# Two items in a trip of the decoder loop, new orders, and the last stage's keys and values made one stage earlier

## The diff under test

The loop takes two bodies in a trip; the registers that hold an item's counts are set once for both. The pieces of all five engines stand in a new order, with some at another offset, some copies on the other of VectorE and ScalarE, and the users of the banks to match. In `front` the units of combined weights come last in each tick from tick 10 on. K and V of the last stage are made in the decoder's last body (n = N + 2) in eight pieces of four batches, K and V in turn, into parts of a tile that holds combined weights of layers done by then.

The diff, cut to its core:

```diff
-        l3(nc, a, sb, sem, banks, t_all, ctxT, ident, l3_weights)
+        l3(nc, a, sb, sem, banks, t_all, ctxT, ident, l3_weights, ahead.l3_kv())
...
+    def l3_kv(self):
+
+        return tuple(self.cq_all[:, 2 * i:2 * i + 2, :].rearrange("p l (b k) -> p (l b) k", k=128) for i in range(2))
...
+        self.made, (self.kT, self.v) = kv is not None, kv or (work.kT, work.v)
...
         if stage == 1:
-            wait(pe, self.k_ready, g)
-            nc.tensor.matmul(self.bank_k[:, 0:bg * SC], w.wk[:, :], ctxT[0:CD, g * bg:(g + 1) * bg, :],
-                             start=True, stop=True).then_inc(self.k_done, 1)
-            wait(pe, self.v_ready, g)
-            for j, b in batches:
-                last = nc.tensor.matmul(self.bank_v[0:SC, j * 128:(j + 1) * 128], ctxT[0:CD, b, :], w.wv[:, :],
-                                        start=True, stop=True)
-            last.then_inc(self.v_done, 1)
-
+            if not self.made:
+                wait(pe, self.k_ready, g)
+                nc.tensor.matmul(self.bank_k[:, 0:bg * SC], w.wk[:, :], ctxT[0:CD, g * bg:(g + 1) * bg, :],
+                                 start=True, stop=True).then_inc(self.k_done, 1)
+                wait(pe, self.v_ready, g)
+                for j, b in batches:
+                    last = nc.tensor.matmul(self.bank_v[0:SC, j * 128:(j + 1) * 128], ctxT[0:CD, b, :], w.wv[:, :],
+                                            start=True, stop=True)
+                last.then_inc(self.v_done, 1)
...
-        if stage == 1:
+        if stage == 1 and not self.made:
...
+        TAIL = l0.STAGES + 4
...
-                    for u in units[:1]:
+                    ahead_of = units[:1] if t < TAIL else units[:0]
+                    for u in ahead_of:
                         cross.tensor_g(pe, u)
...
-                    for u in units[:1]:
+                    for u in ahead_of:
                         cross.tensor_n(pe, u)
...
-                    for u in units:
-                        cross.vector(dve, u)
+                    if t < TAIL:
+                        for u in units:
+                            cross.vector(dve, u)
...
+                    if t >= TAIL:
+                        for u in units:
+                            cross.vector(dve, u)
...
+        kv_banks = banks[0:5]
...
+        s_users = ((0, masked_done[1], 2),
+                    (1, masked_done[3], 2))
...
-            with eng.Fori(4, N - 2) as n:
-                body(n, counts(eng, counters(eng), n))
+            with eng.Fori(4, N - 2, 2) as n:
+                at = counts(eng, counters(eng, 4), n)
+                body(n, at)
+                body(n + 1, {k: at[k + 1] for k in range(-4, 3)})
...
+        turns = {}
...
-            at = {k: eng.alloc_register(f"moves{k}") for k in ks}
+            turns[eng] = turns.get(eng, 0) + 1
+            at = {k: eng.alloc_register(f"moves{k}_{turns[eng]}") for k in ks}
...
-                    moved = moves(pe, n, (-3, -2, 0, 1))
+                    moved = moves(pe, n, (-2, 1))
...
+                    def l3_makes(*units):
+
+                        for u in units:
+                            g, bank = u // 2, kv_banks[u % 5]
+                            if u == 0:
+                                pe.wait_ge(l3_in, l3_weights.COUNT)
+                                pe.wait_ge(masked_done[NG - 1], N)
+                                pe.wait_ge(cmasked_done[NG - 1], N)
+                                pe.wait_ge(oT_ready[1], N)
+                            if u >= 5:
+                                pe.wait_ge(l3_made, u - 4)
+                            if u % 2 == 0:
+                                last = nc.tensor.matmul(bank[:, 0:BG * SC], l3_weights.wk[:, :], ctxT[0:CD, g * BG:(g + 1) * BG, :],
+                                                        start=True, stop=True)
+                            else:
+                                for j in range(BG):
+                                    last = nc.tensor.matmul(bank[0:SC, j * 128:(j + 1) * 128], ctxT[0:CD, g * BG + j, :],
+                                                            l3_weights.wv[:, :], start=True, stop=True)
+                            last.then_inc(l3_done, 1)
...
+                    def l3_takes(*units):
+
+                        for u in units:
+                            gs, bank = slice(u // 2 * BG, (u // 2 + 1) * BG), kv_banks[u % 5]
+                            if u == 0:
+                                dve.wait_ge(l3_in, l3_weights.COUNT)
+                            dve.wait_ge(l3_done, u + 1)
+                            if u % 2 == 0:
+                                nc.vector.tensor_scalar(l3_kT[:, gs, 0:SC], bank[:, 0:BG * SC].rearrange("p (b k) -> p b k", b=BG),
+                                                        l3_weights.bk[:, 0:1], None, ALU.add).then_inc(l3_made, 1)
+                            else:
+                                nc.vector.tensor_tensor(l3_v[0:SC, gs, :], bank[0:SC, :].rearrange("p (b k) -> p b k", b=BG),
+                                                        l3_weights.bv[:, :].unsqueeze(1).to_broadcast([SC, BG, 128]),
+                                                        ALU.add).then_inc(l3_made, 1)
...
+                    if isinstance(n, int) and n == N + 2:
+                        l3_makes(0, 1, 2)
...
+                    if isinstance(n, int) and n == N + 2:
+                        l3_takes(5, 6, 7)
```

More of the change, by code:

```diff
@@ L191, in tensor @@
             pe.wait_ge(self.q_ready, g + 1)
-            pe.wait_ge(self.k_ready, g + 1)
+            if not self.made:
+                pe.wait_ge(self.k_ready, g + 1)
             wait(pe, self.exp_done, bg * g)
             for j, b in batches:
-                last = nc.tensor.matmul(self.bank_s[:, j * SC:(j + 1) * SC], k.qT[:, b, :], k.kT[:, b, 0:SC],
+                last = nc.tensor.matmul(self.bank_s[:, j * SC:(j + 1) * SC], k.qT[:, b, :], self.kT[:, b, 0:SC],
                                         start=True, stop=True)
@@ L205, in tensor @@
             pe.wait_ge(self.pT_ready, g + 1)
-            pe.wait_ge(self.v_ready, g + 1)
+            if not self.made:
+                pe.wait_ge(self.v_ready, g + 1)
             wait(pe, self.att_ready, g)
             for j, b in batches:
-                last = nc.tensor.matmul(self.bank_a[:, j * S:(j + 1) * S], k.v[0:SC, b, :], k.pT[0:SC, b, :],
+                last = nc.tensor.matmul(self.bank_a[:, j * S:(j + 1) * S], self.v[0:SC, b, :], k.pT[0:SC, b, :],
                                         start=True, stop=True)
@@ L611, in _ @@
                             l1.tensor(pe, k - l0.STAGES, g)
-                    for u in units[:1]:
+                    for u in ahead_of:
                         cross.tensor_n(pe, u)
-                    for u in units[1:]:
+                    for u in units[len(ahead_of):]:
                         cross.tensor_g(pe, u)
@@ L783, in decoder @@
         cq_done, cq_ready = ([sem(f"ca_{k}{i}") for i in range(2)] for k in ("q_done", "q_ready"))
+        l3_done, l3_made = sem("l3_kv_done"), sem("l3_kv_made")
+        l3_kT, l3_v = ahead.l3_kv()
         o_done, co_done = sem("sa_o_done"), sem("ca_o_done")
@@ L805, in decoder, with counters @@
         pj = banks[6:8]
[L808 to L818, removed]
+        kv_banks = banks[0:5]
+        s_users = ((0, masked_done[1], 2),
+                    (1, masked_done[3], 2))
+        cs_users = ((1, cmasked_done[3], -1),
+                    (0, cmasked_done[1], 0))
+        pv_users = (("sa_outputs0", oT_ready[0], 1),
+                    ("sa_outputs1", oT_ready[1], 1))
+        cpv_users = (("sa_turn", sa.tnT_ready, 2),
                     ("ca_outputs0", coT_ready[0], -2),
+                    ("ca_turn", ca.tnT_ready, 0),
                     ("ff_turn", ff.tnT_ready, -3),
-                    ("ca_turn", ca.tnT_ready, 0))
-        pj_users = ((("value0", v_ready[0], 1),
-                    ("sa_project", sa_out, 0),
+                    ("ca_outputs1", coT_ready[1], -2))
+        pj_users = ((("sa_project", sa_out, 0),
                     ("query0", q_ready[0], 2),
                     ("key0", k_ready[0], 2),
+                    ("ca_query0", cq_ready[0], 0),
                     ("up", hid_ready, -3),
[L828 to L831, removed]
+                    ("value0", v_ready[0], 2)),
+                    (("ca_project", ca_out, -3),
+                    ("key1", k_ready[1], 2),
                     ("query1", q_ready[1], 2),
-                    ("key1", k_ready[1], 2),
-                    ("down", ff_out, -3)))
+                    ("ca_query1", cq_ready[1], 0),
+                    ("down", ff_out, -3),
+                    ("value1", v_ready[1], 2)))
         def live(n, k):
             return not isinstance(n, int) or 0 <= n + k < N
-        def counters(eng):
-            return {k: eng.alloc_register(f"count{k}") for k in range(-4, 3)}
+        def counters(eng, end=3):
```

(127 more changed lines are left out.)

154 lines of the change are left out of this document (51 added, 103 removed).

## What the kernel has to compute

```python
x = L0(x, ctx)                      # one-head cross-attention over 120 context rows, plus the input
x = L1(x, ctx)                      # attention with the softmax over the tokens, plus the input, then a norm
for l in range(6):                  # the decoder, L2: 16 heads of 64
    tn = norm(x);  x = x + heads(softmax(mask(q(tn) @ k(tn).T)) @ v(tn)) @ sa_ow[l] + sa_ob[l]
    tn = norm(x);  x = x + heads(softmax(mask(q(tn) @ k(ctx).T)) @ v(ctx)) @ ca_ow[l] + ca_ob[l]
    tn = norm(x);  x = x + relu(tn @ w1[l] + b1[l]) @ w2[l] + b2[l]
# L3, the last stage
Q = x @ Wq + bq;  K = ctx @ Wk + bk;  V = ctx @ Wv + bv
out = x + softmax(Q @ K.T * 128 ** -0.5) @ V @ Wo + bo
```

## The kernel as it stood

| what | value |
|---|---|
| time, median of 3 (lowest to highest) | 2205.81 us (2203.39 to 2208.13) |
| the profiled execution's own time | 2210.19 us |
| its span | 2208.4 us |
| mean granted TensorE clock | 0.986 of full |
| PE busy | 2127.5 us, 96% |
| DVE, ACT busy | 1753.1 us and 1754.7 us, 79% each |
| POOL busy | 1431.5 us, 65% |

### Profiler output for the unedited kernel

How to read it: one execution, slowest core, us unless ns; L and a number is a source line. 1 busy time by engine, 2 the same in 40 slices (tenths; PEclk the granted TensorE clock), 3 DMA queues, 4 the chain that set the end, 5 groups by cost and what they waited for, 6 DMA issues and landing times. The chain is left out here.

```text
span 2208.4 us, 95857 instructions
## 1 busy us (share of the span) xinstructions
PE 2127.5 (96%) x31024; PEld 1821.1 (82%) x31024; DVE 1753.1 (79%) x8730; ACT 1754.7 (79%) x7353; POOL 1431.5 (65%) x2634
## 2 busy tenths in 40 slices
PE   6779999999999999999999999999999999999977
PEld 5657888888888888888888888888888888888856
DVE  3548888888888888888888888888888888888844
ACT  2259888888888888888888888888888888888832
POOL 1246677676676676676676676676676676776641
PEclk9999999999999999999999999999999999999987
DMA  7534444545444545444545434545444545444420
GB/s 171 124 88 107 105 97 103 133 115 126 105 94 105 133 113 128 105 92 107 131 110 129 104 92 107 134 111 128 105 93 106 132 115 126 104 95 105 107 67 20
DMA packets 279576, 241.29 MB, mean 109 GB/s; under 512 B 45052, under 2 KB 271460, under 8 KB 279524
## 3 DMA queue, kind: packets, MB, share of 16 engines
q1 hardware_dynamic: 279444, 240.18, 45.7%
q10 hardware_dynamic: 80, 0.49, 0.1%
HBM read 31.89 MB, written 1.05 MB: 15 GB/s over the span
## 5 line engine op out<-in xcount | busy, mean ns | idle before, releaser
L1336 ACT ACTIVATE L_probs<-L_masked,L_least 128x128 f32<-128x128 f32 x1536 | 593.2, 391 | 1.5 <-DVE L_least L1564 1.5
L1336 ACT ACTIVATE L_c_probs<-L_c_masked,L_c_least 128x120 f32<-128x120 f32 x1536 | 584.3, 387 | 3.9 <-DVE L_c_least L1564 3.8
L1457 POOL TENSOR_TENSOR L_probs<-L_probs,L_part 128x512 f32<-128x512 f32 x384 | 395.9, 1042 | 78.1 <-DVE L_part L1583 78.0
L1564 DVE CUSTOM_DVE_ANT_0 L_masked<-bank,L_sa_mask_now 128x128 f32<-128x128 f32 x1536 | 349.3, 284 | 76.0 <-issue 64.1
L1457 POOL TENSOR_TENSOR L_c_probs<-L_c_probs,L_c_part 128x480 f32<-128x480 f32 x384 | 374.3, 997 | 15.2 <-DVE L_c_part L1583 15.2
L1564 DVE CUSTOM_DVE_ANT_0 L_c_masked<-bank,L_ca_mask_now 128x120 f32<-128x120 f32 x1536 | 333.5, 278 | 41.0 <-issue 38.9
L1336 ACT ACTIVATION_READ_ACCUMULATOR L_c_probs<-L_c_masked,L_c_least 128x1 f32 x1536 | 295.7, 193 | 0.0
L1336 ACT ACTIVATION_READ_ACCUMULATOR L_probs<-L_masked,L_least 128x1 f32 x1536 | 294.7, 192 | 0.0
L1596 DVE STREAM_TRANSPOSE L_blocks<-L_probs 128x1024 f32<-128x1024 f32 x192 | 238.3, 1241 | 2.8 <-POOL L_probs L1457 2.8
L1596 DVE STREAM_TRANSPOSE L_c_blocks<-L_c_probs 128x1024 f32<-128x1024 f32 x192 | 238.6, 1243 | 2.4 <-POOL L_c_probs L1457 0.8
L1169 PEld LDWEIGHTS bank<-L_pT,L_v 128*64 128x64 f32 x3072 | 177.2, 137 | 66.3 <-issue 43.7
(11 more groups left out here) (165 smaller groups left out, 4475.9 us busy)
## 6 DMA issues: line engine op xcount, KB each, us to landing
L_pT<-L_blocks SPq DMA_DIRECT2D x768, 128.0 KB, 2.7
L_c_pT<-L_c_blocks SPq DMA_DIRECT2D x768, 128.0 KB, 2.7
comb_q<-in_caqT SPq DMA_DIRECT2D x6, 512.0 KB, 4.5
comb_o<-in_L_xattn_ca_ow SPq DMA_DIRECT2D x6, 512.0 KB, 5.7
L_cq<-L_cq_all SPq DMA_DIRECT2D x12, 256.0 KB, 2.3
L_sa_wo<-in_L_xattn_sa_ow SPq DMA_DIRECT2D x6, 512.0 KB, 3.4
L_co<-L_co_all SPq DMA_DIRECT2D x6, 512.0 KB, 2.9
L_w<-in_L_xattn_ff_w SPq DMA_DIRECT2D x12, 256.0 KB, 3.0
```

The costliest lines, as they stand in the source:

```text
L1336: last = nc.scalar.activation(probs[g // 2][:, g % 2 * GH + j, :, 0:w], masked[g % 2][:, j, :].rearrange("q (b c) -> q b c", b=BLK), ACT.E ...
L1457: nc.gpsimd.tensor_tensor(these, these, over, ALU.mult).then_inc(ready[g], 1)
L1564: last = nc.vector.tensor_tensor_reduce(out=masked[g % 2][:, j, :], in0=bank[j % 2][:, at_ * w:(at_ + 1) * w], in1=mask[:, :], scale=1.0, ...
```

## Measured

Change in run time: -1.0%.

The changed kernel takes 2184.87 us (median of 4, 2182.83 to 2188.06), the kernel before, timed beside it, 2204.60 us. The ratio is 0.9898, with a 95% interval of 0.9877 to 0.9920: faster by 1.0%, about 20 us. All medians are of executions at a granted clock of 0.98 to 0.99; one execution of the new orders with one body in a trip was granted 0.57, took 3555.05 us and is left out.

The account below looks back on a forecast made before the run. The prediction took TensorE to bound the loop and the last stage. Its terms, -4 -8 +2 -1 = -11 us, gave 2195 us, with 2185 to 2207 us expected 8 times in 10.

Parts of the forecast that it names:

- Two bodies in a trip take out half of the trip ends: Decoder loop: 0.11 us lost at each trip end, 45 ends fewer, at most 5 us saved, counted as 4 us.
- The new orders can only take out what little TensorE loses between its matmuls: Decoder loop: TensorE busy 798.6 of 800 us, matmuls unchanged, so reordering only removes small losses or adds waits; no separate size.
- The matmuls of keys and values taken out of the last stage: Last stage: K and V matmuls fill 14.1% of its last 79 us, 11 us; counted as 8 us saved.
- given back in the decoder's last body: Decoder's last body: moved matmuls mostly fill TensorE's idle time, but three last copies after the last addition cost about 2 us.
- The tail of the stages ahead of the decoder: Front, ahead of the decoder: its tail may bring 1 us.
- the drain (from the last item to the last stage) unchanged: Between last item and last stage: left as it is, no term in the sum.
- The way to the other side: Self-attention scores: TensorE waits 0.3 us an item, 29 us over 96, about 2224 us; slower by over 0.2%: chance 0.15.

## Looking back

### Why the prediction failed

The measured 2184.87 us lie just under the predicted range of 2185 to 2207 us. The direction was right, the likeliest time (2195 us) 10 us too high. In the traces the loop gave 16 us where 4 were counted. The last stage's keys and values made one stage earlier gave about 3 us in the traces, and nothing that the times resolve, where 6 were counted. The two errors partly cancel.

**The main cause** is where TensorE's list of pieces is cut into trips. An item is one batch in one layer of the decoder, and its time the distance to the next one on TensorE. The old list ended a trip of the loop behind a query projection of sixteen 128-column matmuls. At each of 90 trip ends the next weights came too late and TensorE lost about 0.12 us. The new list ends it behind a value piece and a cross-attention piece, each of four 512-column matmuls that take 0.86 us, and the loss is gone: 20.58 us for every item. Two runs show it from both sides. The old kernel with only TensorE's trip end moved behind 512-column pieces went from 2208.69 to 2195.00 us and from 20.72 to 20.60 us an item. The new orders with one body in a trip and the end moved behind the down projection's 128-column matmuls went from 2186.61 to 2209.22 us, the whole gain, and from 20.58 to 20.87 us an item.

**What the time at a trip end is** stands in the traces. TensorE's instruction stream works through an addition, the branch and the register settings before the next weight load: 1.11 us from that addition to the load in the kernel before (median over the trips), and the load starts 0.13 us after the last setting. Matmuls that were handed out but have not started hide this for as long as they run. In the kernel before these are 18 of 128 columns, the last of which starts after 0.97 us, so the load is late. In the changed kernel they are 18 too, but eight have 512 columns, and the next trip's first matmul is due only after 2.35 us. With the trip end moved behind the down projection they are 14, the last starting after 0.80 us: 0.17 us less cover than behind the old query projection, which is the difference between its loss of 0.29 us and 0.12 us. With the counts of a trip set twice on TensorE at that same place, the load came 1.44 us after the addition and the item went from 20.87 to 21.20 us, both 0.33 us more. The Trainium skill, page "TensorE: Matmul & The Clock Gate", section "Architectural detail: the array is 16× 32×32, not 1× 128×128", gives TensorE a queue of 64 instructions that can pull weight loads ahead of matmuls in flight. The traces agree in direction: the load came late where short matmuls stood last, and not where long ones did. How many entries the queue has, no run here shows.

**Two bodies in a trip take out half of the trip ends, 4 us.** This is the step that failed, twice over. Taken as the cause it is wrong: two bodies with the old orders measured 0.9992 (0.9978 to 1.0007), since the trip then needs one register instruction more on TensorE, for eight counts in place of seven, and each end cost 0.29 us; and the new orders took 20.58 us an item with one body in a trip as well. Taken as a size it is too small: the 88 items of the steady loop gave 16.0 us, of which 88 times (20.72 - 20.60) = 10.6 us are the trip ends, all of them and not half. The loss of 0.11 us at one end had been read from the right rows, at an end slightly longer than most: the usual query at a trip end takes 0.95 us, with the rest of the 0.12 us in the pieces right behind it. The prediction then asked how many ends the change removes, and not what at an end takes the time or what could hide it.

**The new orders can only take out what little TensorE loses between its matmuls.** Right as a bound, but that little was never added up. Besides the trip ends there were 1827.0 - 88 x 20.72 = 3.6 us of longer items, 3.0 us of it in the five at the ends of layers, where TensorE waited for moves of probabilities; with the new orders, in one body or in two, all 88 items are alike. The other 88 x 0.02 = 1.8 us lie between the pieces; what took them out wasn't tried. Which of the five new lists ended the waits for the moves wasn't tried; it is not TensorE's trip end, as they stayed with that alone moved.

**The matmuls of keys and values taken out of the last stage give 8 us, less 2 given back in the decoder's last body.** The mechanism held: in the chain of waits TensorE's matmuls fill 40% of the last 79 us with these in the stage and some 10% without, and exponentials and maxima bind it then. The size did not: with the two made in the last stage again, all else as changed, that stage took 38.1 in place of 33.7 us and the drain 1.3 us less, 3.1 us net, and the timed medians, 2184.59 and 2184.87 us, show none of it; their intervals leave room for about 6 us either way. 14.1% of the chain could not be taken out whole, as the chain through ScalarE and VectorE was close behind. (The other traces bear out the stage's own share: 33.1 to 34.4 us with keys and values made ahead, 38.1 to 41.1 us without.)

**The tail of the stages ahead of the decoder 1 us, the drain (from the last item to the last stage) unchanged.** Not visible. The first matmul of the decoder came after 114.7 us before and 114.6 us after; over the traces of all eight kernels it came between 110.0 and 115.8 us with either version of the front. The two traces' drains differ by 4.0 us, but over all traces they lie between 98.6 and 101.1 us with the whole of the change's last body, and between 98.2 and 102.6 us with the old orders, so little of it can be put down to the change.

**The way to the other side**, TensorE waiting for VectorE's masks between the two halves of the scores for 0.3 us an item, did not happen: none of the 88 items is longer than 20.58 us.

### What to carry to other kernels

Where one engine is saturated in a hardware loop, read its period from start to start and compare the same piece at the end of a trip and inside it; the busy share shows nothing of a loss like this. Before unrolling, turn the list so that the trip ends behind the longest queued instructions of that engine: here the sequence stayed the same, and that alone took the kernel from 2208.69 to 2195.00 us. Unrolling that sets more registers at the trip end can give back all that it saves, as two bodies in a trip with the old orders did (0.9992).

### What the runs showed of the hardware

- From the addition that closes a trip to the next weight load TensorE's stream took 1.11 us in the kernel before, 0.21 us of it the branch instruction, and 1.44 us in the run with seven counts set twice. The 1.11 us cost 0.12 us an item behind 18 matmuls of 128 columns that had not started, and 0.29 us behind 14.
- With eight matmuls of 512 columns on end, a value piece and a cross-attention piece, among the 18 not yet started, the same stretch cost nothing that the trace shows: in the changed kernel, which sets eight counts and two offsets of moves there, the last setting was done 0.9 us before the next trip's weights were loaded.
- The front ran the same instructions at different speeds from one execution to the next. In two executions of the new front the first pass of the context's keys after the scores took 1.97 us in one and 1.07 us in another, and the decoder began at 114.6 and 110.8 us. These 3.8 us are more than the 3.1 us that the traces show for making the last stage's keys and values early. The granted clock reads 1.00 in both stretches, so the cause stays open. The Trainium skill, page "TensorE: Matmul & The Clock Gate", section "What's actually happening", says that the slow start of a kernel varies from run to run; the traces agree that the start varies, and do not show that the clock did it.
